# A selective-scan tower on one core: the third token block of 13 states summed by ScalarE and GpSimd, and seven steps placed elsewhere

### Which function is being tuned?

```python
h = tok(x)                                      # einsum over 8 tables of rank 32
# L0_attn on layernorm(h)
x, z = split(h @ in_proj_w)
xc = silu(conv_b + sum_k conv_w[k] * shifted(x, k))      # 4 taps
dt_r, Bm, Cm = rmsnorm of the three parts of xc @ x_proj_w.T
dt = softplus(dt_r @ dt_proj_w.T + dt_bias);  A = -exp(A_log)
# for each of 16 states n:
h_n[t] = exp(dt[t] * A[n]) * h_n[t-1] + dt[t] * Bm[t, n] * xc[t]
ys[t]  = sum_n Cm[t, n] * h_n[t]
h = h + ((ys + D * xc) * silu(z)) @ out_proj_w.T
h = h + ffn(layernorm(h))                       # dense + one of four low-rank parts, by a gate
```

### Which lines change?

In 13 of the 64 steps of each batch (`THIRD`) the third token block (`tb` 2) is scaled by ScalarE into a new buffer `y_third` and added into `y_acc` by GpSimd, as the fourth block is in all but one of 16 states; VectorE does one sum less in these steps. The counts of `stt_done` follow from a table, two semaphores are added, and `sp_tmp` becomes one buffer in place of two. At the same time some pieces are placed in other slots (`Z_SLOT`, `D_AT`, `A_ZS`, `V_S`, `V_M`, `V_SUM`), and in the steps where a finished group is transposed back TensorE's pieces of the layers beside stand one transposed block earlier or later.

```diff
@@ -43,9 +43,9 @@
 X_SLOT = {4 * (25 + c) + 3: c for c in range(16)}
 XP_SLOT = {4 * (29 + 2 * q) + m: (q, m) for q in range(8) for m in range(4)}
 BCT_SLOT = 4 * 47 + 1
-Z_SLOT = {46: 4, 51: 5, 58: 6, 65: 7, 72: 8, 75: 9, 79: 10, 84: 11, 187: 12, 196: 13, 198: 14, 201: 15,
+Z_SLOT = {46: 4, 51: 5, 58: 6, 65: 7, 72: 8, 75: 9, 79: 10, 86: 11, 187: 12, 192: 13, 199: 14, 202: 15,
           238: 0, 249: 1, 252: 2, 255: 3}
-D_AT = ((32, 35, 38, 41), (90, 95, 100, 105), (167, 172, 177, 182), (206, 211, 217, 222))
+D_AT = ((32, 35, 38, 41), (90, 95, 100, 105), (167, 171, 175, 179), (206, 211, 217, 222))
 D_SLOT = {slot: (g, i) for g in range(4) for i, slot in enumerate(D_AT[g])}
 
 Z_FIRST = {44: 0, 47: 1, 50: 2, 53: 3, 62: 4, 66: 5, 70: 6, 74: 7, 83: 8, 84: 9, 88: 10, 95: 11}
@@ -62,19 +62,19 @@
 A_EXP = {4 * (h + 24) + 1: tp for tp, h in HALVES}
 A_XM = {4 * (h + 26) + 1: tp for tp, h in HALVES}
 A_OUT = {4 * (h + 32): tp for tp, h in HALVES}
-A_ZS = {3: 0, 24: 1, 67: 2, 82: 3, 100: 4, 111: 5, 225: 6, 235: 7}
-A_ZS_FIRST = {58: 0, 67: 1, 76: 2, 84: 3, 100: 4, 111: 5, 225: 6, 235: 7}
+A_ZS = {7: 0, 24: 1, 71: 2, 82: 3, 100: 4, 111: 5, 225: 6, 235: 7}
+A_ZS_FIRST = {58: 0, 71: 1, 76: 2, 84: 3, 100: 4, 111: 5, 225: 6, 235: 7}
 A_TAP = {4 * (27 + c) + 1: c for c in range(16)}
 A_SILU = {4 * (29 + 2 * q) + 2: q for q in range(8)}
 A_SP = {slot + 5: gi for slot, gi in D_SLOT.items()}
 
-V_S = {4 * h + (42, 80)[half]: (tp, half) for tp, h in HALVES for half in range(2)}
-V_M = {4 * (h + 20) + 1: tp for tp, h in HALVES}
+V_S = {4 * h + (49 if tp else 42, 81)[half]: (tp, half) for tp, h in HALVES for half in range(2)}
+V_M = {4 * (h + 20) + 3: tp for tp, h in HALVES}
 V_SC = {4 * (h + 23) + 3: tp for tp, h in HALVES}
 V_CH = {4 * (h + 24) + 3: tp for tp, h in HALVES}
 V_ADD = {4 * h + (109, 126)[half]: (tp, half) for tp, h in HALVES for half in range(2)}
 V_CONV = A_TAP
-V_SUM = {slot + 8: gi for slot, gi in D_SLOT.items()}
+V_SUM = {slot + 7: gi for slot, gi in D_SLOT.items()}
 V_E2, V_NORM, A_NORM, V_SCALE = 24, 4 * 45 + 2, 4 * 46, 4 * 47 + 2
 P_E2, P_NORM = V_E2 + 5, A_NORM + 4
 P_RS = {slot + 4: tp for slot, tp in A_RS.items()}
@@ -93,9 +93,30 @@
 
 
 
+
+THIRD = (26, 27, 28, 29, 30, 33, 34, 35, 36, 37, 38, 39, 40)
+
+def by_vector(S, tb):
+
+    if tb == TB - 2:
+        return S % STEPS not in THIRD
+    return tb < TB - 1 or S % 16 == 15
+
+SUMS_BEFORE = [0]
+for at in range(TB * STEPS):
+    SUMS_BEFORE.append(SUMS_BEFORE[at] + by_vector(at // TB, at % TB))
+
 def stt_count(S, tb):
 
-    return 49 * (S // 16) + 3 * (S % 16) + tb
+    return SUMS_BEFORE[-1] * (S // STEPS) + SUMS_BEFORE[TB * (S % STEPS) + tb]
+
+def third_count(S):
+
+    return len(THIRD) * (S // STEPS) + sum(s < S % STEPS for s in THIRD)
 
 
 def scaled_count(S):
@@ -106,11 +127,6 @@
 def pool_count(S):
 
     return 14 * (S // 16) + S % 16 - 1
-
-
-def by_vector(S, tb):
-
-    return tb < TB - 1 or S % 16 == 15
 
 
 def ge(eng, sem, value):
@@ -256,7 +272,8 @@
         fl_sb = sb("fl_sb", [P, HB, LC])
         dt_sb = sb("dt_sb", [P, 2, GT, L])
         u_sb = sb("u_sb", [P, 2, GT, L])
-        sp_tmp = sb("sp_tmp", [P, 2, L])
+        sp_tmp = sb("sp_tmp", [P, L])
+        y_third = sb("y_third", [P, GT * P])
         xcg = sb("xcg", [P, GT, L])
         szg = sb("szg", [P, 2, L])
         dBx = sb("dBx", [P, NX, L])
@@ -274,7 +291,7 @@
         a_sb = sb("a_sb", [P, DT, N])
         ident = sb("ident", [P, P])
         ones_sb = sb("ones_sb", [P, P])
-        zero_sb = sp_tmp[:, 0, 0:P]
+        zero_sb = sp_tmp[:, 0:P]
         cw_sb = sb("cw_sb", [P, DT, 4])
         cb_sb = sb("cb_sb", [P, DT])
         dtb_sb = sb("dtb_sb", [P, DT])
@@ -340,8 +357,8 @@
 
         m_free, x_free, f_free, p_free = sem("m_free"), sem("x_free"), sem("f_free"), sem("p_free")
 
-        scan_done, stt_done, part_scaled, part_added, gate_done, routed, shifted, bc_done, c_copied, dt_done = (
-            sem(n) for n in ("scan_done", "stt_done", "part_scaled", "part_added", "gate_done", "routed", "shifted", "bc_done",
+        scan_done, stt_done, part_scaled, part_added, third_scaled, third_added, gate_done, routed, shifted, bc_done, c_copied, dt_done = (
+            sem(n) for n in ("scan_done", "stt_done", "part_scaled", "part_added", "third_scaled", "third_added", "gate_done", "routed", "shifted", "bc_done",
                              "c_copied", "dt_done"))
         var1_done, mv2_done, rms_done, rstd1_done, rstd2_done, rrms_done, root_chain, rrms_chain, rstd1_near, rstd2_near, rrms_near, newton = (
             sem(n) for n in ("var1_done", "mv2_done", "rms_done", "rstd1_done", "rstd2_done", "rrms_done", "root_chain", "rrms_chain", "rstd1_near", "rstd2_near",
@@ -573,6 +590,18 @@
                 if (S - 2) % 16 == 14:
                     add_part(S - 2)
 
+            def add_third(S):
+
+                tb = TB - 2
+                if S < 0 or by_vector(S, tb):
+                    return
+                pool.wait_ge(third_scaled, third_count(S) + 1)
+                if by_vector(S - 1, tb):
+                    pool.wait_ge(stt_done, stt_count(S - 1, tb) + 1)
+                else:
+                    pool.wait_ge(third_added, third_count(S))
+                nc.gpsimd.tensor_tensor(y_acc[:, tb, :], y_acc[:, tb, :], y_third[:, :], ALU.add).then_inc(third_added, 1)
+
             steps_taken = [0]
 
             def closer(y, v, tmp):
@@ -629,6 +658,7 @@
                         if n == 0:
                             pool.wait_ge(dtu_done, 4 * G + i + 1)
                         if i == 3:
+                            add_third(S - 3)
                             add_parts(S)
                         ge(pool, scan_done, 4 * S + i + 1 - NX)
                         nc.gpsimd.tensor_tensor(dBx[:, (4 * S + i) % NX, :], u_sb[:, g % 2, i, :], b_row[:, s % 4, :], ALU.mult) \
@@ -738,8 +768,10 @@
                     pe.wait_ge(scan_done, 4 * S + 4)
                 if s % 16 == 0 and tb < 2:
                     ge(pe, gate_done, 4 * (G - 1) + tb + 3)
+                elif tb == 0 and by_vector(S - 1, TB - 2):
+                    pe.wait_ge(stt_done, stt_count(S - 1, 2) + 1)
                 elif tb == 0:
-                    pe.wait_ge(stt_done, stt_count(S - 1, 2) + 1)
+                    pe.wait_ge(third_scaled, third_count(S - 1) + 1)
                 elif tb == 1:
                     pe.wait_ge(part_scaled, scaled_count(S - 1) + 1)
                 else:
@@ -992,14 +1024,13 @@
                 if back:
                     for half in range(2):
                         y_back(it, s, half)
-                        fill_at(it, 4 * s + half)
+                        if half == 0:
+                            fill_at(it, 4 * s)
                 for tb in range(TB):
                     if it.scan:
                         states_transposed(it, s, tb)
-                    if not back:
+                    if tb or not back:
                         fill_at(it, 4 * s + tb)
-                    elif tb in (1, 2):
-                        fill_at(it, 4 * s + tb + 1)
 
             def fold(c, k):
 
@@ -1075,6 +1106,8 @@
                 else:
                     if tb == TB - 1:
                         dve.wait_ge(part_added, pool_count(S - 1) + 1)
+                    elif not by_vector(S - 1, tb):
+                        dve.wait_ge(third_added, third_count(S))
                     else:
                         dve.wait_ge(stt_done, stt_count(S - 1, tb) + 1)
                     nc.vector.scalar_tensor_tensor(out=y_acc[:, tb, :], in0=hT_ps[:, tb % 2, :],
@@ -1095,7 +1128,7 @@
 
                 bank = x_ps if dt_in_x(gn, g, i) else m_ps
                 dve.wait_ge(sp_done, 4 * gn + i + 1)
-                nc.vector.scalar_tensor_tensor(out=dt_sb[:, gn % 2, i, :], in0=bank[:, :], scalar=0.0, in1=sp_tmp[:, i % 2, :],
+                nc.vector.scalar_tensor_tensor(out=dt_sb[:, gn % 2, i, :], in0=bank[:, :], scalar=0.0, in1=sp_tmp[:, :],
                                                op0=ALU.max, op1=ALU.add).then_inc(dt_done, 1)
 
             def first_moments(ba):
@@ -1322,10 +1355,10 @@
 
             def softplus_part(gn, g, i, part):
 
-                bank, tmp, base = x_ps if dt_in_x(gn, g, i) else m_ps, sp_tmp[:, i % 2, :], 2 * (4 * gn + i)
+                bank, tmp, base = x_ps if dt_in_x(gn, g, i) else m_ps, sp_tmp[:, :], 2 * (4 * gn + i)
                 if part == 0:
                     act.wait_ge(dt_mm, 4 * gn + i + 1)
-                    ge(act, dt_done, 4 * gn + i - 1)
+                    ge(act, dt_done, 4 * gn + i)
                     nc.scalar.activation(tmp, bank[:, :], ACT.Abs).then_inc(sp_chain, 1)
                 elif part == 1:
                     act.wait_ge(sp_chain, base + 1)
@@ -1419,6 +1452,14 @@
                 act.wait_ge(hT_ready, 4 * S + tb + 1)
                 nc.scalar.activation(y_acc[:, tb, :] if n == 0 else y_part[:, S % 2, :], hT_ps[:, tb % 2, :], ACT.Copy,
```

(10 more changed lines are left out.)

### What does the profiler show before the change?

One profiled execution on the slowest core, in us unless ns is written; L12 is line 12 of the kernel. 1 busy time (PEld: TensorE's weight loads), 2 busy tenths in 40 slices (PEclk: granted clock), 3 DMA queues, 4 the chain that ended last, 5 costly groups with the idle time before them and its releaser, 6 DMA issues.

```text
span 4557.1 us, 52913 instructions
## 1 busy us (share of the span) xinstructions
PE 3809.6 (84%) x15905; PEld 2160.1 (47%) x15905; DVE 4008.3 (88%) x4832; ACT 2619.3 (57%) x3902; POOL 3482.8 (76%) x2980
## 2 busy tenths in 40 slices
PE   8777668898898888888888988888888888888798
PEld 4444444454444544444444544445444444444444
DVE  2779999999999999999999999999999999999910
ACT  2556656665566665666566655666566656665500
POOL 0677798878897788877898788977898778989800
PEclk9888769999999999999999999999999999999999
DMA  5344235464555445454454545545455544544454
GB/s 174 107 146 138 91 103 170 141 194 135 160 180 159 151 154 171 143 180 140 163 173 147 177 138 165 179 152 165 139 164 158 179 143 147 183 158 157 136 164 145
DMA packets 368174, 702.74 MB, mean 154 GB/s; under 512 B 32289, under 2 KB 138929, under 8 KB 367762
## 3 DMA queue, kind: packets, MB, share of 16 engines
q1 hardware_dynamic: 226160, 434.79, 29.2%
q10 hardware_dynamic: 140194, 260.37, 18.0%
q0 software_dynamic: 1536, 4.20, 0.3%
HBM read 573.13 MB, written 126.10 MB: 153 GB/s over the span
## 4 chain that ended last, share of the span: by engine, by line
DVE 34%; PE 26%; issue 19%; POOL 15%; ACT 4%; DMA 1%; DVEq 1%; ACTq 0%; POOLq 0%; SPq 0%
DVE h_sb L1260 15%; DVE y_acc L1080 11%; POOL dBx L634 10%; PE hT_ps L748 6%; PE f_ps L799 6%; PE f_ps L835 3%; PE m_ps L900 3%; POOL y_acc L567 3%; DVE cz L1143 3%; PE f_ps L730 2%; ACT dA_ps L1599 2%; ACT y_part L1420 1%; PE hT_ps L761 1%; PE f_ps L788 1%; DVE dt_sb L1098 1%
## 5 line engine op out<-in xcount | busy, mean ns | idle before, releaser
L634 POOL TENSOR_TENSOR dBx<-u_sb,b_row 128x512 f32<-128x512 f32 x2048 | 2568.0, 1275 | 451.0 <-DVE h_sb L1260 447.7
L1260 DVE TENSOR_TENSOR_SCAN h_sb<-dA_ps,dBx 128x512 f32<-128x512 f32 x2048 | 2470.6, 1216 | 147.0 <-ACT dA_ps L1599 74.4
L1599 ACT ACTIVATE dA_ps<-dt_sb,a_sb 128x512 f32<-128x512 f32 x2048 | 1405.1, 689 | 985.7 <-DVE h_sb L1260 960.3
L748 PE MATMUL hT_ps<-ident,h_sb 128*128 128x128 f32 x8192 | 1329.6, 290 | 447.3 <-DVE y_acc L1080 398.0
L748 PEld LDWEIGHTS hT_ps<-ident,h_sb 128*128 128x128 f32 x8192 | 997.4, 148 | 1470.6 <-DVE y_acc L1080 595.6
L1080 DVE SCALAR_TENSOR_TENSOR y_acc<-hT_ps,c_now,y_acc 128x512 f32<-128x512 f32 x1472 | 1075.0, 730 | 40.5 <-PE hT_ps L748 39.7
L799 PE MATMUL f_ps<-w_ring,y_ring 128*128 128x512 f32 x2048 | 1050.0, 605 | 0.0
L567 POOL TENSOR_TENSOR y_acc<-y_acc,y_part 128x512 f32<-128x512 f32 x448 | 569.6, 1271 | 186.2 <-ACT y_part L1420 184.9
L835 PE MATMUL f_ps<-w_ring,h2nT 128*128 128x512 f32 x1024 | 549.3, 629 | 25.6 <-DVE res L1132 25.6
L1420 ACT ACTIVATE y_part<-hT_ps,c_now 128x512 f32<-128x512 f32 x448 | 307.2, 686 | 259.9 <-PE hT_ps L748 256.1
L900 PE MATMUL m_ps<-lowT,m_ring 128*128 128x512 f32 x736 | 382.1, 644 | 53.9 <-DVE cz L1146 40.9
(11 more groups left out here) (171 smaller groups left out, 2833.5 us busy)
## 6 DMA issues: line engine op xcount, KB each, us to landing
b_row<-b_rows ACTq DMA_DIRECT2D x512, 256.0 KB, 3.4
w_ring<-w_o SPq DMA_DIRECT2D x256, 512.0 KB, 4.0
y_ring<-y_spill SPq DMA_DIRECT2D x256, 256.0 KB, 4.5
w_ring<-w_f SPq DMA_DIRECT2D x128, 512.0 KB, 4.1
m_ring<-m_in SPq DMA_DIRECT2D x256, 128.0 KB, 4.1
u_sb<-xc_spill SPq DMA_DIRECT2D x32, 1024.0 KB, 8.1
xcg<-xc_spill SPq DMA_DIRECT2D x32, 1024.0 KB, 8.0
silu_z_spill<-z_st ACTq DMA_DIRECT2D x64, 512.0 KB, 3.2
```

What stands on the lines that cost most here:

```text
L634: nc.gpsimd.tensor_tensor(dBx[:, (4 * S + i) % NX, :], u_sb[:, g % 2, i, :], b_row[:, s % 4, :], ALU.mult) \
L748: mm = nc.tensor.transpose(hT_ps[:, tb % 2, i * P:(i + 1) * P], h_sb[:, (4 * S + i) % NH, tb * P:(tb + 1) * P], ident[:, :])
L1260: nc.vector.tensor_tensor_scan(h_sb[:, (4 * S + i) % NH, :], dA_ps[:, i % 2, :], dBx[:, (4 * S + i) % NX, :], 0.0, ALU.mult, ALU.add).then ...
L1599: nc.scalar.activation(dA_ps[:, i % 2, :], dt_sb[:, g % 2, i, :], ACT.Exp, scale=a_sb[:, 4 * g + i, n:n + 1]).then_inc(exp_done, 1)
```

### How fast was the old version?

| | |
|---|---|
| time, median of 3 runs | 4560.03 us (4550.03 to 4563.05) |
| profiled execution: its time, its span | 4558.94 us, 4557.1 us |
| mean granted TensorE clock | 0.935 |
| TensorE busy (matmul) | 3809.6 us, 84% |
| VectorE busy | 4008.3 us, 88% |
| ScalarE busy | 2619.3 us, 57% |
| GpSimd busy | 3482.8 us, 76% |
| sums of token blocks on VectorE | 1472 of 730 ns |
| additions of the fourth block on GpSimd | 448 of 1271 ns |
| scaled copies of the fourth block on ScalarE | 448 of 686 ns |
| chain of work that ended last | VectorE 34%, TensorE 26%, issue 19%, GpSimd 15%, ScalarE 4% |

### What happened to the run time?

The kernel now needs 1.0% less time.

The changed kernel took 4513.63 us, the median of four runs (4500.84 to 4522.16), beside 4560.81 us for the kernel before (4550.03 to 4563.05): ratio 0.9898, 95% interval 0.9884 to 0.9912. The profiled execution of the changed kernel is the longest of its four, with a span of 4520.4 us.

The account below looks back on a forecast made before the run. The prediction took VectorE to bound the kernel beside the convolution, TensorE next: 4560 - 42 (sums moved) + 5 (last batch) - 10 (re-placements) = 4513 us, 8 times in 10 between 4472 and 4556 us.

Parts of the forecast that it names:

- VectorE sets the pace beside the convolution, and TensorE is the next limit: Beside the convolution: VectorE busy 19.79 of 20 us, TensorE 18.38; TensorE waited only some 8 us in 120 us.
- Six of the 9.5 us per batch are kept, 42 us in seven batches: Beside the convolution: 13 sums removed from VectorE, 9.5 us per batch; 6 us kept in seven batches, 42 us.
- The last batch loses 5 us: Last batch, without convolution: GpSimd's step of 7.6 us exceeds VectorE's 6.3, or 7.1 with three sums; some 5 us lost.
- way to a slower kernel: GpSimd's additions delay VectorE's scans, and ScalarE holds back exponentials behind the scaling; near 4616 us; slower given 0.12.
- The re-placements give 1.5 us per batch, 10 us in all: Stretches such as 1360 to 1380 us, VectorE busy 17.51 of 20: 1.5 us per batch gained, 10 us in all.
- The terms add: Whole kernel: the gains and the loss are summed, 4560 - 42 + 5 - 10 = 4513 us.
- GpSimd, already full elsewhere, might lose its lead and put the additions on the path: GpSimd, full in stretches such as 1280 to 1300 us: additions wholly on the path cost 56 us; slower given 0.12.

### Why the prediction came out as it did

The main cause of the gain, by the medians, is work taken from the engine that set the pace. Beside the convolution of the batch ahead that engine was VectorE, and with the third block alone moved off it the kernel took 4525.89 us where the kernel before took 4559.06 (ratio 0.9922, interval 0.9901 to 0.9944). The second cause is the re-placements of pieces in other slots, which alone gave 4532.50 us (ratio 0.9933, interval 0.9910 to 0.9957). As the intervals overlap, that the first is the larger is not shown. Together they gave 4513.63 us. The predicted 4513 us lies so close to that time by luck: terms of the sum missed in opposite directions.

- *VectorE sets the pace beside the convolution, and TensorE is the next limit.* Right for steps 36 to 40. With half of the columns of an output product left out, TensorE had 5.9 us less to do there; the kernel before kept its 34.6 us, the changed kernel fell from 34.20 to 32.86 us. Cutting GpSimd's new addition to a quarter left 34.20 us. In steps 34 to 36 TensorE was a limit already before the change: the cut product took 0.9 us off there.
- *Six of the 9.5 us per batch are kept, 42 us in seven batches.* Nearly right. With the third block alone, steps 26 to 44 of these batches lost 37.0 us in sum, 5.8 us in each of batches 1 to 6 and 2.4 us in the first. In the changed kernel the same stretches lost 31.3 us: four of batches 1 to 6 were as short as with the third block alone (161.5 us), the two others took 164.4 us, and 2.0 of these 2.9 us lie in steps 34 to 36 (22.3 beside 20.3 us), where the granted clock was 0.93 in place of 1.00. In steps 36 to 40, where TensorE is densest, four sums of 0.73 us were taken away and 0.44 us was gained (34.64 to 34.20): here the slack of the next engine in each step decided how much of the offload was kept.
- *The last batch loses 5 us.* The sign and the engine were right, the size was half of it: steps 26 to 44 went from 128.1 to 138.0 us, and back to 127.3 with GpSimd adding only a quarter of the third block's columns, to 126.7 with the third block left to VectorE there. The term counted only how much longer GpSimd's step is than VectorE's, and even that (7.6 less 7.1 us by 13 steps, some 7 us) it rounded down. It left out the wait that the additions make, which the prediction named only in its way to a slower kernel: ScalarE waited 9.5 us in steps 36 to 40 for the addition that frees the single buffer, and the scans waited 5.0 us for the exponentials behind it.
- *The re-placements give 1.5 us per batch, 10 us in all.* This is the step that missed most: alone they gave 26.6 us. The prediction looked at one stretch with idle VectorE; the gains lie in several, for instance 1.4 us in steps 16 to 20, 1.7 us in steps 40 to 44 and 3.2 us in steps 48 to 52 of a batch. Which of the seven re-placements does what was not tried, and behind step 44 a higher granted clock may have a part in it (0.97 beside 0.88 in steps 44 to 50 of one batch).
- *The terms add.* They do not: 33.2 and 26.6 us alone make 59.8, and 47 us were measured. The difference of 13 us is within what the intervals leave open, but the traces show an overlap: in steps 40 to 44 the third block alone gains 2.2 us, the re-placements alone 1.7, and both together 2.2, as both shorten the same stretch. The prediction had no such overlap; it took back part of what the re-placements gave beyond their 10 us.
- *GpSimd, already full elsewhere, might lose its lead and put the additions on the path.* It did so in the last batch. In steps 36 to 40 of a batch with a convolution beside it GpSimd was busy for 31.84 of 34.20 us and did not set the pace.

The Trainium skill, "Perfetto Trace Analysis", section "Optimizing Scalar/DVE Operations", says that offloading to ScalarE or even GpSimd may make sense where VectorE is saturated, and warns that GpSimd and VectorE share a port, so that an offload between them might not help. The trace agrees with the first where VectorE set the pace, beside the convolution. As to the warning, the scans beside the new additions took 1212 ns, beside 1216 before, so no loss shows in them. A loss that would fit it shows in VectorE's five small products per batch whose two inputs both lie in SBUF (`bc_sq`, `bcn`): they took 16.1 us in all eight batches before, 34.7 us after, 48.6 us with the third block alone and 34.6 us with the re-placements alone. The last figure shows that not only the offload lengthens them; what they cost in time was not tried.

### What carries over to other kernels?

Offload from the engine that sets the pace, and price it by the slack of the next one in the same steps: here taking 9.5 us of work per batch off VectorE made a batch 5.8 us shorter beside the convolution, since TensorE, next in line, had been busy for 32.76 of 34.64 us in four such steps. Ask for each repetition of the loop whether the pace-setter is the same in it: the last batch had no convolution, and there the same move cost 10 us. Parts that shorten the same stretch are not summed: measure each alone before crediting the total.

### What did the runs show of the hardware?

VectorE's copy of 128 by 64 elements once per batch (`c_now`) has no fixed length. Over the eight batches of the changed kernel it took 0.77 to 4.48 us, and in the traces of the kernel before, the changed kernel and the two kernels with one part alone each copy ends within about 0.1 us of the end of one of GpSimd's instructions. Two batches of the changed kernel in order of time, VectorE's copy first, then GpSimd's products beside it (start, length, in us):

```profile
2783.14 1.33 DVE L1305 COPY c_now<-bcn 128x64 f32<-128x64 f32 x1
2784.51 1.41 DVE L1104 TENSOR_SCALAR y_acc<-hT_ps,c_now 128x512 f32<-128x512 f32 x2
...
3301.97 3.78 DVE L1305 COPY c_now<-bcn 128x64 f32<-128x64 f32 x1
3305.79 1.41 DVE L1104 TENSOR_SCALAR y_acc<-hT_ps,c_now 128x512 f32<-128x512 f32 x2
```

```profile
2781.92 2.51 POOL L680 TENSOR_TENSOR xcg<-xcg,szg 128x512 f32<-128x512 f32 x2
2784.38 2.50 POOL L664 TENSOR_TENSOR dBx<-u_sb,b_row 128x512 f32<-128x512 f32 x2
...
3300.77 2.49 POOL L680 TENSOR_TENSOR xcg<-xcg,szg 128x512 f32<-128x512 f32 x2
3303.23 2.47 POOL L664 TENSOR_TENSOR dBx<-u_sb,b_row 128x512 f32<-128x512 f32 x2
```

The first copy ends as GpSimd goes from one pair of instructions to the next (2784.4). The second does not end at that change (3303.2) but with the second pair (3305.7); why it was passed over there, no run shows. The Trainium skill, "SBUF — State Buffer", section "Who interferes with whom", says that a VectorE copy in a two-port mode and a GpSimd instruction contend for a shared pair of ports, and that the loser blocks fully. The trace fits that, with 0.77 to 4.48 us for the same copy and its end always just behind that of a GpSimd instruction; that the copy runs in such a mode is not shown.

Batches with the long copy are longer by more than its own 2.45 us: with the third block left to VectorE in the last batch, those of batches 2 to 5 with the copy at 1.32 to 1.33 us take 518.8 to 518.9 us, the one at 3.77 us takes 525.6. Part of the rest lies where TensorE's granted clock was lower in that batch, as in steps 34 to 36: 22.3 us at 0.93, beside 20.3 us at 1.00. Whether the long copies make the runs scatter is open. The kernel with the third block alone, whose copies took at most 1.46 us in its profile, has runs within 2.8 us; those with the re-placements spread over 14 to 21 us. But the runs of the kernel before spread over 13 and 19 us, with copies of at most 2.72 us in its profile. No run changed the copy alone.
